# A fused transformer layer on one core: the side work of the next chunk begins two steps later

### Which function is being tuned?

```python
def attn(x):                    # causal, with ALiBi, on the normalised rows
    q, k, v = (proj(W, b) for W, b in ((Wq, bq), (Wk, bk), (Wv, bv)))
    scores = einsum('bhqd,bhkd->bhqk', q, k) / sqrt(16) + slopes * distances
    scores = where(causal, scores, finfo.min)
    ctx = einsum('bhqk,bhkd->bhqd', softmax(scores), v)
    return ctx @ Wo + bo
def ffn(x):                     # weights rounded to -1, 0, 1
    return ((sigmoid(x @ q(w1).T) * (x @ q(w2).T)) @ q(w3).T)
x = x + attn(layernorm(x))
x = x + ffn(layernorm(x))
```

### Which lines change?

In chunks 1 and 2 the eight side groups of the next chunk stand in steps 2 to 9 of the chunk, where they stood in steps 0 to 7; in chunk 0 they stay where they were. The statistics of the next chunk's rows move from step 12 to 14 of the kernel, and from step 27 to 29 of chunk 1 (kernel steps 43 to 45); the scaling, two steps behind each, moves with them, from 14 to 16 and from 45 to 47. The load of the last chunk's rows is issued two steps later, and one load of keys a step later. The turns are spread anew, since their program reads the places of the side groups and of the normalisation.

```diff
-    LOADS_AT, TURNS_AT = [None, 2, 6, 6], 8
+    LOADS_AT, TURNS_AT = [None, 2, 8, 8], 8
...
-        lst = pre_groups(c + 1) if c + 1 < NCH else []
+        lst = [None, None] + pre_groups(c + 1) if c + 1 < NCH else []
         if c == 0:
-            lst = [None, lst[6], lst[7], ("gamma",), None, lst[4], None, lst[5], ("bo",), None]
+            lst = [None, lst[8], lst[9], ("gamma",), None, lst[6], None, lst[7], ("bo",), None]
...
-    LN_AT = {0: 12, 1: 27, 2: -9, 3: -9}
+    LN_STEPS = [14, phase0[1] + 29]
...
-        if c >= 1 and ph == POST_AT[c] + 3 or ph in (LN_AT[c], LN_AT[c] + 2):
+        if c >= 1 and ph == POST_AT[c] + 3 or s in LN_STEPS or s - 2 in LN_STEPS:
             room -= 1.3
...
-                if ph == 3 and c + 2 < NCH:
+                if ph == (3 if c == 0 else 5) and c + 2 < NCH:
                     load_x(c + 2)
...
-                if (c >= 1 and ph == POST_AT[c] + 2) or ph == LN_AT[c] + 1:
+                if (c >= 1 and ph == POST_AT[c] + 2) or s - 1 in LN_STEPS:
                     powers += 1
                     power(powers)
...
-                    if ph == LN_AT[c]:
+                    if s in LN_STEPS:
                         if h == 0:
-                            dve.wait_ge(x_in, 16 * (c + 3))
+                            dve.wait_ge(x_in, 16 * (LN_STEPS.index(s) + 3))
                         ins = nc.vector.bn_stats(st[:, h, :], xin[:, h, :])
...
-                    if ph == LN_AT[c] + 2:
+                    if s - 2 in LN_STEPS:
```

### What does the profiler show before the change?

One profiled execution on the slowest core, in us unless ns is written; L12 is line 12 of the kernel. 1 busy time (PEld: TensorE's weight loads), 2 busy tenths in 40 slices (PEclk: granted clock), 3 DMA queues, 4 the chain that ended last, 5 costly groups with the idle time before them and its releaser, 6 DMA issues.

```text
span 617.6 us, 10828 instructions
## 1 busy us (share of the span) xinstructions
PE 584.6 (95%) x3448; PEld 364.1 (59%) x3448; DVE 462.5 (75%) x1204; ACT 364.4 (59%) x781; POOL 183.4 (30%) x394
## 2 busy tenths in 40 slices
PE   7889889999999999999999999999999999999997
PEld 5565456565657565555556565555455556566487
DVE  5878998677878876578787878788888888812187
ACT  3456457665654547567475456576676576587721
POOL 7646422361342241340212422203200220252510
PEclk9999899999999999999999999999999999999999
DMA  7995743752313116423131131146141130011001
GB/s 201 276 279 161 192 123 91 205 164 64 88 37 105 37 39 195 143 78 88 38 93 30 38 105 35 53 128 170 37 123 36 38 89 1 0 47 46 2 18 34
DMA packets 27452, 57.50 MB, mean 93 GB/s; under 512 B 5316, under 2 KB 14916, under 8 KB 23940
## 3 DMA queue, kind: packets, MB, share of 16 engines
q1 hardware_dynamic: 27156, 56.43, 32.6%
q10 hardware_dynamic: 240, 0.39, 0.3%
HBM read 40.69 MB, written 14.80 MB: 90 GB/s over the span
## 4 chain that ended last, share of the span: by engine, by line
PE 76%; DVE 15%; issue 4%; ACT 2%; POOL 1%; DMA 1%; ACTq 0%; POOLq 0%; DVEq 0%
PE pO L1182 19%; PE pS L1163 19%; PE pM L1143 17%; DVE pm L1352 5%; PE pM L1118 5%; DVE pM L1355 3%; PE pM L1051 3%; PE pM L1126 3%; PE pM L1104 2%; PE pM L1059 2%; PE pS L1118 1%; PE pS L1051 1%; PE pM L1163 1%; ACT probs L955 1%; DVE st L1240 1%
## 5 line engine op out<-in xcount | busy, mean ns | idle before, releaser
L955 ACT ACTIVATE probs<-pS 128x512 f32<-128x512 f32 (+3 forms) x610 | 288.9, 548 | 159.3 <-PE pS L1163 157.1
L1352 DVE TENSOR_REDUCE pm<-pM 128x1 f32<-128x512 f32 x384 | 239.0, 680 | 42.8 <-PE pM L1143 42.1
L1143 PE MATMUL pM<-kst,qst 126*128 126x512 f32 (+3 forms) x640 | 228.1, 386 | 10.3 <-DVE pm L1355 3.8
L1163 PE MATMUL pS<-qst,kst 128*128 128x512 f32 (+3 forms) x610 | 234.1, 401 | 3.6 <-ACT probs L955 2.2
L1163 PEld LDWEIGHTS pS<-qst,kst 128*128 128x128 f32 x610 | 114.0, 190 | 82.5 <-issue 43.4
L1143 PEld LDWEIGHTS pM<-kst,qst 126*128 126x128 f32 x640 | 120.2, 191 | 50.6 <-DVE pm L1352 14.7
L1355 DVE CUSTOM_DVE_ANT_0 pM<-pM,mask 128x128 f32<-128x128 f32 (+3 forms) x256 | 118.7, 517 | 38.8 <-PE pM L1143 38.5
L831 POOL TENSOR_SCALAR_AFFINE_SELECT probs<-probs 128x128 f32<-128x128 f32 x256 | 75.6, 308 | 217.5 <-ACT probs L955 210.0
L1182 PE MATMUL pO<-probs,vals 128*17 128x512 f32 (+3 forms) x1264 | 133.5, 537 | 0.0
L1182 PEld LDWEIGHTS pO<-probs,vals 128*17 128x17 f32 x1264 | 29.9, 97 | 65.1 <-issue 38.8
L1118 PE MATMUL pM<-x2T,wT 128*128 128x256 f32 x264 | 39.0, 288 | 1.4 <-DVE pm L1355 0.7
(11 more groups left out here) (161 smaller groups left out, 402.8 us busy)
## 6 DMA issues: line engine op xcount, KB each, us to landing
kst<-parts SPq DMA_DIRECT2D x78, 256.0 KB
qst<-parts SPq DMA_DIRECT2D x30, 256.0 KB, 4.0
parts<-qk_hl SPq DMA_DIRECT2D x28, 256.0 KB, 4.3
ctx_dram<-ctx_raw SPq DMA_DIRECT2D x15, 256.0 KB, 3.6
xin<-in_L_attn_x SPq DMA_DIRECT2D x5, 512.0 KB, 4.8
out<-work SPq DMA_DIRECT2D x8, 256.0 KB, 4.2
work<-ctx_dram SPq DMA_DIRECT2D x7, 256.0 KB
work<-rden_dram SPq DMA_DIRECT2D x7, 256.0 KB
```

The lines of the kernel that those rows point to most:

```text
L955: nc.scalar.activation(probs[:, n % PSLOTS, q0:CH], score(n)[:, q0:CH], ACT.Exp)\
L1143: pe.matmul(max_bank(x)[:, 0:N], qst[0:R_MAX, u % QSLOTS, h, t * P:(t + 1) * P], kst[0:R_MAX, n % KSLOTS, h, 0:N], start=True, stop=True). ...
L1163: pe.matmul(score(n)[:, q0:CH], kst[0:R_END, sl, h, b:b + P], qst[0:R_END, u % QSLOTS, h, q0:CH], start=True, stop=True).then_inc(scores_r ...
L1352: nc.vector.tensor_reduce(dst, bank, AX.X, ALU.max).then_inc(max_free, 1)
```

### How long did it take before?

| | before |
|---|---|
| median of three runs | 620.85 us (620.85 to 621.74) |
| the profiled execution: time, span | 619.34 us, 617.6 us |
| TensorE busy | 584.6 us, 95% |
| VectorE busy | 462.5 us, 75% |
| ScalarE busy | 364.4 us, 59% |
| GpSimd busy | 183.4 us, 30% |
| mean granted clock of TensorE | 0.994 |

### What was predicted before the run?

TensorE was taken to set the time nearly everywhere, VectorE at the end of chunk 0 and late in chunk 1. From 620.85 us, gains of 1.4 and 1.3 and 0.7 given back made about 618.9 us, range 616.3 to 621.7.

### Did it help?

Slower: a run takes 0.78% more time than it did.

| | before | after |
|---|---|---|
| median of four runs | 621.12 us | 625.95 us |
| ratio of after to before | | 1.0078, 95% interval 1.0049 to 1.0107 |
| the profiled execution: time, span | 619.34 us, 617.6 us | 626.31 us, 624.6 us |
| TensorE busy | 584.6 us | 586.3 us |
| VectorE busy | 462.5 us | 461.8 us |

What follows compares the result with a forecast made beforehand.

Steps and rivals of the forecast that it cites:

- VectorE is the limit at the end of chunk 0 and late in chunk 1: 87 to 92 us: VectorE busy 4.93 of 5 us, TensorE 4.05; 210 to 215 us: 4.77 against 3.66.
- taking the row statistics out gains 1.4 and 1.3 us: Each series costs VectorE about 2.2 us; moved behind the swap, 1.4 us return in chunk 0, 1.3 late in chunk 1.
- 0.7 us given back at the starts of the two chunks: Steps 16, 17, 48 and 49 lose their side group and VectorE gets the normalisation close by: 0.7 us for both.
- the first gain: End of chunk 0, unit 4's turns in steps 10 to 13: 1.4 us forecast from moving the first statistics.
- The sum, 620.85 - 1.4 - 1.3 + 0.7 us: Time before, less the two gains, plus what is given back: about 618.9 us.
- the first give-back: Start of chunk 1, steps 16 and 17: its share of the 0.7 us forecast for both places.
- The strongest way to a slower kernel: Chunk 1's four GpSimd splits delay clears; 2.5 us reach TensorE, gain only 1 us: 622.4 us; slower by over 0.2%: 0.17.
- The range of 616.3 to 621.7 us: Whole kernel: range around the predicted 618.9 us; chances 0.58 faster by over 0.2%, 0.25 within, 0.17 slower.
- the second crowd: Late in chunk 1, unit 8's turns in steps 37 to 44: VectorE is the limit; 1.3 us gain forecast.

### Why was the prediction wrong?

The main cause: SyncE works through its program in order, and the shift of two steps put the store of chunk 1's second projection behind a wait for another transfer. Before, that store was issued at 116.6 us, well ahead of the store of the reciprocal denominators (128.0 us). After, SyncE stored the denominators at 124.8 us, waited until they had landed, issued two loads, and came to the projection's store at 129.9 us. The fourth projection needs the buffer which that store empties: ScalarE waited 8.3 us for it, and TensorE 7.0 us for ScalarE. With SyncE's wait moved behind the store (in what follows, "with the store first"), and everything else as in the change, the kernel took 617.46 us, 0.42% faster than before (ratio 0.9958, 0.9942 to 0.9973) instead of 0.78% slower. The same edit in the kernel before changed nothing (1.0007, 0.999 to 1.0025).

Point by point:

- **VectorE is the limit at the end of chunk 0 and late in chunk 1, and taking the row statistics out gains 1.4 and 1.3 us: right, and somewhat small.** By the traces, the stretch ahead of chunk 1's first unit (from the opening of unit 3 to that of unit 4) took 16.6 us where it was 18.5, and the one ahead of chunk 2's first unit (from unit 6 to unit 8) 65.2 us where it was 66.9: gains of 1.8 and 1.7 us. The granted clock from 87 to 92 us is 1.00 where it was 0.89. With only the normalisation put back (and SyncE's wait behind the store) the kernel took 620.5 us, 3.0 us more than with it late.
- **0.7 us given back at the starts of the two chunks: too small for the one and too large for the other.** With the store first, the stretch from unit 4 to unit 6 took 2.2 us longer than before, which is more than the first gain. With the normalisation put back it took only 0.7 us longer, so 1.5 us of it are the normalisation in its new place. The stretch from unit 8 to unit 10 took 0.4 us less than before. With the side groups and the normalisation late only in chunk 2, the kernel took 618.33 us, ratio 0.9962: that half has most of what the whole is worth.
- **The sum, 620.85 - 1.4 - 1.3 + 0.7 us: the step that failed, by a term left out.** It counted TensorE's and VectorE's work and took the order of the other programs as harmless. With the wait moved its total comes out: 2.0 us less were forecast, and 2.1 us less by the medians, or 2.6 us by the ratio, were measured. In part that is luck, since both gains and the first give-back were larger than forecast and made up for each other. The missing term is the 9.1 us by which the spans of the changed kernel and of the one with the store first differ. Of it, 6.2 us are TensorE's wait (6.99 against 0.83 us), 1.7 us are the value projections behind it (3.62 against 1.89 us for the same eight matrix products, at a granted clock of 0.52), and 0.5 us are a second, smaller wait of the same kind in chunk 2, where ScalarE waits 2.34 us for a store and TensorE 0.62 us for ScalarE (0.16 us with the store first). The other 0.7 us are not assigned.
- **The strongest way to a slower kernel, GpSimd's four splits in diagonal steps, at 622.4 us: wrong.** They did fall into diagonal steps, between the clears, three of them ahead of the 3.15 us of adding bo. In the kernel with the store first they stand in the same places, and it is faster than before. That part of the profile was the wrong one to fear: the splits are on GpSimd, but what must follow them is a store in SyncE's program, and its place there was not read. The range of 616.3 to 621.7 us had no room for such a wait.

The reading that would have found it needs the kernel before alone. Its SyncE timeline shows the store of chunk 1's third projection, then the denominators at 128.0 us, a wait until 129.8 us, and the fourth store at 131.2 us. In the program the spreading is tied to step 5 of the chunk and the stores to the step after each projection; moving the projections by two steps moves two more stores across that wait. The buffers are two, so each store may be late only until the second projection after it: the fourth store can be late, the second cannot.

The Trainium skill, DMA: Bandwidth & Descriptors, in the section on the anatomy of one DMA, states that a wait on a semaphore happens on the issuing sequencer ahead of dispatch, and that the DMA engines do not wait on semaphores. The trace agrees: in the changed kernel the store's data was ready at 124.1 us and its issue began at 129.89 us, and all of that time lies ahead of the issue. With the store first it began at 125.16 us.

### What carries over to other kernels?

A shift of work on the compute engines also reorders the programs that issue its transfers. List, for each store, which waits stand ahead of it in its issuer's program after the shift, and which buffer it frees and when the next writer wants it; a wait inside that program delays everything behind it, related or not. Where a program must wait for one transfer before it issues the next, put the independent stores between the two, as moving one wait a step later did here for 8 us. And test the halves of a shift apart: here the half in chunk 2 carried most of the gain (618.33 us of its own, 617.46 us for both), and the half in chunk 1 brought the stall.

### What did the runs show of the hardware?

**The price of a stall went on after it.** TensorE stood still for 7.0 us, and from 137 to 142 us its granted clock was 0.52, the lower of its two levels (1.2 GHz of 2.4) for nearly the whole stretch. The eight products of the value projections took 3.62 us; with the store first, at a clock of 1.00, they took 1.89 us.

**The second transfer of a store landed late.** The last part of the second projection's store, issued at 130.50 us right behind the two 256 KB loads of the reciprocals, had landed by 135.7 us, 5.2 us later, while the DMA engines were busy for 0.85 of the time from 130 to 137 us, at 285 GB/s. The median of these stores in the same kernel is 3.4 us. The second transfer of the store that stands right behind these loads took 5.3 us in the kernel before and 6.1 us with the store first, but both of the store issued at 116.59 us in the kernel before, behind one 512 KB load, took 4.9 us too. That the loads did it was not tried apart.

**The clock stayed up with the statistics moved.** The windows from 90 to 100 us, first of the kernel before and then of the changed one:

```profile
90.00:100.00 10.00, 9.51 (x60) 6.29 (x58) 9.32 (x32) 6.56 (x17) 4.13 (x11) 0.83 0.08 22
```

```profile
90.00:100.00 10.00, 9.43 (x72) 5.39 (x71) 8.96 (x32) 7.74 (x20) 3.84 (x11) 1.00 0.24 65
```

The clock is 1.00 there in both kernels with the first statistics in step 14 (the changed one and the one with the store first), and 0.83 in all four with them in step 12. Ahead of it, from 80 to 90 us, TensorE was busy for 9.14 us of 10 in the first two and for 8.43 to 8.60 us in the others. How much of the gain is the clock's was not measured apart. An estimate from the two rows: 10 us at 0.83 in place of 1.00 are 1.7 us of work at full clock, nearly the whole of the 1.8 us by which chunk 1's first unit came closer to the unit before it.

**The clock can fall behind the second crowd too.** The windows behind the crowd late in chunk 1, first of the kernel before and then of the kernel before with SyncE's wait moved, which have the same work there:

```profile
214.00:219.00 5.00, 5.00 (x37) 3.23 (x37) 3.39 (x14) 2.06 (x5) 0.76 (x3) 1.00 0.01 2
```

```profile
214.00:219.00 5.00, 4.34 (x24) 2.91 (x27) 3.38 (x18) 0.98 (x2) 0.29 (x1) 0.66 0.13 31
```

From the opening of unit 6 to that of unit 8 the first took 66.9 us and the second 68.3 us. The three kernels with these statistics in step 43 also scatter more: their executions lie 2.8 to 4.2 us apart (25, 10 and 10 of them), those of the two with them in step 45 and no stall 0.9 and 1.3 us (6 and 8). That this fall of the clock is what makes them scatter is not shown. If it is, part of the gain in the medians is that the change leaves no room for it.
